# Two-layer mixer on one core: the recurrence placed between the coupling cycles, and window attention divided after the values instead of before

## The edit

Two things. The front part's order: the global network and the first two coupling cycles now stand at places 12 to 36, the recurrence at 37 to 50 (the end of the first local layer's slots, its drain and its tail), the third cycle at 51 to 60, and all that follows is six places later. Since the cycles update `xn` in place, ScalarE first copies it to `xn1` for the recurrence's residual.

The window attention: TensorE turns the weights as they leave Exp. Their values product swaps its operands, so the result comes out by tokens; VectorE multiplies it by 1/sum, TensorE turns it by four transposes, and ScalarE copies it to `ff` from bank 0. GpSimd's multiplication is gone. The k projection goes ahead of the q projection, which waits for the copy of an earlier tile, and ScalarE asks for the table that holds both Ln and Exp ahead of `exps`.

```diff
-        CYCLE_0, SECOND, OUT0 = 25, 25 + 10 * CYCLES, 48 + 10 * CYCLES
+        WKV0 = 37
+        CYCLE_AT, SECOND, OUT0 = (17, 27, WKV0 + 14), WKV0 + 24, WKV0 + 47
...
@@ block0, the same on each engine, TensorE here @@
+                yield from network((0, 1))
+                for c in range(2):
+                    yield from place.until(WKV0 + c)
+                    pe.wait_ge(cycle[c].sem, cycle[c].at(b, 6))
                     product(w("wk"), z_c, c).then_inc(k_ps.sem, 1)
...
+                yield from network((2,))
...
@@ ScalarE, block0 @@
+                for c in range(2):
+                    yield from place.until(11 + c)
+                    act.wait_ge(xn_c.sem, xn_c.at(b, c + 1))
+                    fn(xn1[:, cols(c)], xn[:, cols(c)], ACT.Copy).then_inc(xn1_c.sem, 1)
...
@@ TensorE, layer_part @@
+                    mm(ps[:, 1, :], cols, wk, start=True, stop=True).then_inc(qk_tile.sem, 1)
+                    if i >= 3:
+                        pe.wait_ge(o_sb.sem, o_sb.at(li, i - 2))
                     mm(ps[:, 0, :], cols, wq, start=True, stop=True).then_inc(qk_tile.sem, 1)
-                    mm(ps[:, 1, :], cols, wk, start=True, stop=True).then_inc(qk_tile.sem, 1)
...
                 def turn_p(i):
-                    pe.wait_ge(p_norm.sem, p_norm.at(li, i + 1))
+                    pe.wait_ge(p_sb.sem, p_sb.at(li, i + 1))
...
-                            last = mm(ps[e * DH:(e + 1) * DH, 2, hp * P + u * DH:hp * P + (u + 1) * DH],
-                                      v_win[:, i, 2 * hp + e, :] if u else v_shift[:, shift_slot(i), 2 * hp + e, :],
-                                      p_turned[:, a, hp * P + u * DH:hp * P + (u + 1) * DH], start=True, stop=True)
+                            last = mm(ps[u * DH:(u + 1) * DH, 2, (2 * hp + e) * DH:(2 * hp + e + 1) * DH],
+                                      p_turned[:, a, hp * P + u * DH:hp * P + (u + 1) * DH],
+                                      v_win[:, i, 2 * hp + e, :] if u else v_shift[:, shift_slot(i), 2 * hp + e, :], start=True, stop=True)
                     last.then_inc(o_ps.sem, 1)
+                def turn_o(i):
+                    pe.wait_ge(rotated.sem, rotated.at(li, min(i + 3, NT)))
+                    pe.wait_ge(o_norm.sem, o_norm.at(li, i + 1))
+                    for hp in range(PAIRS):
+                        last = nc.tensor.transpose(ps[:, 0, hp * P:(hp + 1) * P], p_win[:, i % 2, hp * P:(hp + 1) * P], ident)
+                    last.then_inc(o_turned.sem, 1)
...
                     if n >= 2:
                         values(n - 2)
                     next(aside, None)
+                    if n >= 2:
+                        turn_o(n - 2)
@@ ScalarE, layer_part: take_o now also comes one place later in the slot @@
+                    act.wait_ge(o_turned.sem, o_turned.at(li, i + 1))
+                    fn(ff[:, :, i * P:(i + 1) * P], ps[:, 0, :].rearrange("p (h n) -> p h n", h=PAIRS), ACT.Copy).then_inc(o_sb.sem, 1)
                 def exps(i):
+                    tables(ACT.Ln)
                     act.wait_ge(s_sub.sem, s_sub.at(li, i + 1))
@@ VectorE, layer_part: outputs(n - 2) is called in slot n, after tops(n - 1) and one place @@
-                    nc.vector.reciprocal(rden[:, i % 2, :], den[:, i % 2, :]).then_inc(p_den.sem, 1)
+                    by_weight, by_head = den[:, i % 2, :].rearrange("p (a h) -> p a h", a=2), rden[:, i % 2, :].rearrange("p (h e) -> p e h", e=2)
+                    nc.vector.reciprocal(by_head[0:DH, :, :], by_weight[0:DH, :, :])
+                    for a in range(2):
+                        last = nc.vector.reciprocal(by_head[DH:P, 1 - a, :], by_weight[DH:P, a, :])
+                    last.then_inc(p_den.sem, 1)
+                def outputs(i):
+                    dve.wait_ge(p_den.sem, p_den.at(li, i + 1))
+                    dve.wait_ge(o_ps.sem, o_ps.at(li, i + 1))
+                    tt(by_row(p_win[:, i % 2, 0:INNER]), by_row(ps[:, 2, :]),
+                       rden[:, i % 2, :].rearrange("p (h u) -> p h u", u=1).broadcast_to((P, HEADS, DH)), ALU.mult).then_inc(o_norm.sem, 1)
@@ GpSimd @@
-                def weights(i):
-                    p = by_head(p_win[:, i % 2, :], P)
-                    pool.wait_ge(p_den.sem, p_den.at(li, i + 1))
-                    add(p, p, each(rden[:, i % 2, :], P), ALU.mult).then_inc(p_norm.sem, 1)
```

More of the change, by code:

```diff
@@ L241, in build @@
         hpad0 = sig("hpad0")
+        xn1_c = sig("xn1_c", 2)
         mix_a, mixed = sig("mix_a", 2), sig("mixed", 2)
@@ L394, in block0 @@
                     turn4(c, lambda i: xn_tt[:, i, :]).then_inc(xn_ps.sem, 1)
+                yield from place.until(12)
+                pe.wait_ge(xn_c.sem, xn_c.at(b, 2))
+                pe.wait_ge(mean_done.sem, mean_done.at(b, 1))
+                mm(ps[0:64, 7, 0:1], w("gc1"), mean_c[:, :], start=True, stop=True).then_inc(gc_ps.sem, 1)
+                yield from place.until(14)
+                pe.wait_ge(gc_sb.sem, gc_sb.at(b, 1))
+                mm(ps[:, 7, 1:2], w("gc2", 64), g1[0:64, :], start=True, stop=True).then_inc(gc_ps.sem, 1)
@@ new lines, in block0, with network @@
+                yield from place.until(16)
+                pe.wait_ge(gc_sb.sem, gc_sb.at(b, 2))
+                mm(ps[:, 7, 2:3], w("gc3", 32), g2[0:32, :], start=True, stop=True).then_inc(gc_ps.sem, 1)
+                def network(cycles):
+                    for cy in cycles:
+                        at = CYCLE_AT[cy]
+                        for c in range(2):
+                            yield from place.until(at + c)
+                            if cy == 2:
+                                pe.wait_ge(wkv[c].sem, wkv[c].at(b, 15))
+                            elif cy:
+                                pe.wait_ge(cycle[c].sem, cycle[c].at(b, 3 * cy))
+                            else:
+                                pe.wait_ge(xn_c.sem, xn_c.at(b, c + 1))
+                                pe.wait_ge(mixed.sem, mixed.at(b, c + 1))
+                                if c:
+                                    pe.wait_ge(gc_sb.sem, gc_sb.at(b, 3))
+                            product(w("cn1"), xn, c).then_inc(cn_ps.sem, 1)
+                        for c in range(2):
+                            yield from place.until(at + 2 + c)
+                            pe.wait_ge(cn_sb.sem, cn_sb.at(b, 8 * cy + c + 1))
+                            for q in range(2):
+                                lo = c * HALF + q * 256
+                                last = mm(ps[q * 64:(q + 1) * 64, 6 + c, 0:256], w("cn2"), k_c[:, lo:lo + 256], start=True, stop=True)
+                            last.then_inc(cn_ps.sem, 1)
+                        for c in range(2):
+                            yield from place.until(at + 4 + c)
+                            pe.wait_ge(cn_sb.sem, cn_sb.at(b, 8 * cy + 2 + c + 1))
+                            for h in range(2):
+                                at_p = c * 64 + h * 32
+                                last = mm(ps[at_p:at_p + 32, 6 + c, 256:HALF], cn3_low[:, :] if h else w("cn3")[:, 0:32],
+                                          v_c[:, c * 256:(c + 1) * 256], start=True, stop=True)
+                            last.then_inc(cn_ps.sem, 1)
+                        for c in range(2):
+                            yield from place.until(at + 6 + c)
+                            pe.wait_ge(cn_sb.sem, cn_sb.at(b, 8 * cy + 4 + c + 1))
+                            rows = slice(c * 64, (c + 1) * 64)
+                            for h in range(2):
+                                last = mm(ps[:, 6 + c, h * 256:(h + 1) * 256], cn4_half[rows, h, :], aa[rows, 0:256], start=True, stop=True)
+                            last.then_inc(cn_ps.sem, 1)
+                        for c in range(2):
+                            yield from place.until(at + 8 + c)
+                            pe.wait_ge(cn_sb.sem, cn_sb.at(b, 8 * cy + 6 + c + 1))
+                            product(twist, xn, c).then_inc(cn_ps.sem, 1)
@@ L404, in block0 @@
                 for c in range(2):
-                    yield from place.until(15 + c)
+                    yield from place.until(WKV0 + 4 + c)
                     pe.wait_ge(v_sb.sem, v_sb.at(b, c + 1))
                     product(w("wr"), z_c, c).then_inc(r_ps.sem, 1)
[L409 to L455, removed]
@@ L755, in block0 @@
                 for c in range(2):
-                    yield from place.until(12 + c)
+                    yield from place.until(11 + c)
+                    act.wait_ge(xn_c.sem, xn_c.at(b, c + 1))
+                    fn(xn1[:, cols(c)], xn[:, cols(c)], ACT.Copy).then_inc(xn1_c.sem, 1)
+                yield from place.until(13)
+                act.wait_ge(gc_ps.sem, gc_ps.at(b, 1))
+                fn(g1[0:64, :], ps[0:64, 7, 0:1], ACT.Gelu, bias=v("gc_b1", 64), scale=1.0 / T).then_inc(gc_sb.sem, 1)
@@ new lines, in block0, with network @@
+                yield from place.until(15)
```

(96 more changed lines are left out.)

45 lines of the change are left out of this document (10 added, 35 removed).

## The program it belongs to

```python
# layer 0, "front": both branches read the same normalised x
xn = layernorm(x)
h = ln1(xn);  z = h + (h - shift(h)) * ts
k, v, r = z @ Wk.T, z @ Wv.T, sigmoid(z @ Wr.T)
x1 = xn + r * wkv(u, k, v)          # running max, exp, log, scan over the tokens
s = x1 + sigmoid(..) * (relu(..)**2 @ Wcv)
gf = global_net(xn.mean(tokens))    # three small gelu layers
out = xn
for _ in range(3):                  # the coupling cycles
    tf = sigmoid(gelu(gelu(gelu(out@w1+b1)@w2+b2)@w3+b3)@w4+b4)
    out = out + (0.1 + ar*(0.7*gf + 0.3*tf - 0.5)*2) * twist(out)
x = x + s * silu(out)
# layer 1: a full attention on cos/sin of q and k, times silu of two local layers:
for l in range(2):
    h = shift_token(x)
    q, k, v = split(h @ wqkv)       # 8 heads of 64
    q, k = rotary(l2norm(q)*qs, l2norm(k)*ks)
    # windows of 64 queries against 128 keys: their own and the window before
    attn = softmax(where(mask, q @ k.T, -big))
    x = x + (attn @ v) @ wo
    x = x + mlp(layernorm(shift_token(x)))   # gelu-gated
```

## Baseline

| | before |
|---|---|
| time, median of 3 runs | 3392.9 us (3392.42 to 3395.39) |
| profiled execution: its time / its span | 3392.35 / 3390.5 us |
| TensorE matmul busy | 2495.8 us, 74% |
| TensorE weight load busy | 1405.7 us, 41% |
| VectorE busy | 2032.8 us, 60% |
| ScalarE busy | 1720.8 us, 51% |
| GpSimd busy | 885.9 us, 26% |
| granted TensorE clock, mean | 0.866 |
| chain that ended last | PE 41%, DVE 26%, issue 15%, ACT 14%, POOL 2% |

### Its profile

How to read it: one execution, slowest core, us unless ns; L and a number is a source line. 1 busy time by engine, 2 the same in 40 slices (tenths; PEclk the granted TensorE clock), 3 DMA queues, 4 the chain that set the end, 5 groups by cost and what they waited for, 6 DMA issues and landing times.

```text
span 3390.5 us, 42783 instructions
## 1 busy us (share of the span) xinstructions
PE 2495.8 (74%) x15888; PEld 1405.7 (41%) x15888; DVE 2032.8 (60%) x3331; ACT 1720.8 (51%) x2879; POOL 885.9 (26%) x452
## 2 busy tenths in 40 slices
PE   4676787776876777866778677786786867868776
PEld 2343343443534434444345343443444434444433
DVE  5457484664837658375583846738457384673564
ACT  4447364463644636356463554635645355553543
POOL 0024050231502315023240323303233032420432
PEclk8788898888988889888899788897888978889898
DMA  1000000000010000100101001010000100001010
GB/s 56 25 10 15 22 21 16 27 15 25 18 32 13 12 26 18 32 13 12 29 15 33 16 9 32 12 32 16 21 20 12 34 15 21 23 9 32 18 38 11
DMA packets 47157, 72.59 MB, mean 21 GB/s; under 512 B 6224, under 2 KB 22992, under 8 KB 46672
## 3 DMA queue, kind: packets, MB, share of 16 engines
q1 hardware_dynamic: 46928, 69.57, 7.9%
HBM read 33.90 MB, written 4.19 MB: 11 GB/s over the span
## 4 chain that ended last, share of the span: by engine, by line
PE 41%; DVE 26%; issue 15%; ACT 14%; POOL 2%; SPq 0%; DMA 0%; DVEq 0%; POOLq 0%; ACTq 0%
PE ps L526 6%; PE ps L669 4%; PE ps L385 4%; ACT big L725 4%; PE ps L642 3%; PE ps L610 3%; ACT L725 3%; PE ps L538 3%; PE ps L600 2%; PE ps L675 2%; DVE work L1266 2%; DVE big L1270 2%; PE ps L565 2%; DVE den L1290 2%; PE ps L566 2%
## 5 line engine op out<-in xcount | busy, mean ns | idle before, releaser
L725 ACT ACTIVATE big<-ps 128x512 f32<-128x512 f32 x896 | 492.0, 596 | 515.1 <-PE ps L600 212.6
L1393 POOL TENSOR_TENSOR work<-work,big 128x1024 f32<-128x1024 f32 x128 | 313.5, 2449 | 1515.2 <-DVE big L1270 1515.2
L1389 POOL TENSOR_TENSOR work<-work,rden 128x1024 f32<-128x1024 f32 x128 | 244.9, 1913 | 819.3 <-DVE rden L1292 819.3
L1290 DVE TENSOR_REDUCE den<-work 128x8 f32<-128x1024 f32 x128 | 155.6, 1216 | 292.7 <-ACT work L725 291.9
L600 PE MATMUL ps<-const,work 128*128 128x128 f32 x1024 | 169.3, 314 | 134.2 <-POOL work L1389 117.5
L1397 POOL TENSOR_TENSOR work<-work,rn 128x1024 f32<-128x1024 f32 x128 | 264.0, 2062 | 10.0
L1275 DVE TENSOR_REDUCE ssq<-big 128x16 f32<-128x1024 f32 x128 | 154.0, 1203 | 165.8 <-ACT big L725 165.8
L610 PE MATMUL ps<-big,v_shift 128*64 128x64 f32 x2048 | 181.4, 253 | 69.7 <-ACT big L725 69.7
L610 PEld LDWEIGHTS ps<-big,v_shift 128*64 128x64 f32 x2048 | 164.7, 166 | 136.3 <-issue 136.3
L385 PE MATMUL ps<-z_c,front_w 128*128 128x512 f32 x256 | 157.0, 723 | 80.5 <-DVE z_c L1178 42.4
L600 PEld LDWEIGHTS ps<-const,work 128*128 128x128 f32 x1024 | 135.8, 161 | 191.3 <-POOL work L1389 127.6
(11 more groups left out here) (215 smaller groups left out, 5310.8 us busy)
## 6 DMA issues: line engine op xcount, KB each, us to landing
v_shift<-v_win SPq DMA_DIRECT2D x240, 128.0 KB, 2.2
mlp_w<-in_mlps SPq DMA_DIRECT2D x16, 533.0 KB, 4.9
layer_w<-in_layers SPq DMA_DIRECT2D x32, 256.0 KB, 3.4
layer_w<-in_layers SPq DMA_DIRECT2D x16, 512.0 KB, 5.0
x_in<-in_x SPq DMA_DIRECT2D x8, 512.0 KB, 4.7
out<-work SPq DMA_DIRECT2D x8, 512.0 KB, 3.7
big<-in_table SPq DMA_DIRECT2D x1, 2048.0 KB, 9.9
front_w<-in_front SPq DMA_DIRECT2D x1, 1408.0 KB, 5.7
```

What stands on the lines that cost most here:

```text
L725: return nc.scalar.activation(out, in_, func, **more)
L1290: nc.vector.tensor_reduce(den[:, i % 2, :], by_row(p_win[:, i % 2, :]), axis=AX, op=ALU.add).then_inc(p_sum.sem, 1)
L1389: add(p, p, each(rden[:, i % 2, :], P), ALU.mult).then_inc(p_norm.sem, 1)
L1393: add(rot[:, i % 2, :], rot[:, i % 2, :], rot_sin, ALU.add).then_inc(rot_sum.sem, 1)
```

## Expected

The limiting engine was taken to vary by slot: VectorE full with the recurrence, TensorE and ScalarE busiest beside the coupling cycles. Terms -55 - 70 - 50 + 105 = -70 us gave 3322 us, range 3240 to 3400.

## On the chip

Run time went up by 0.51%.

The changed kernel took 3412.31 us (median of 5 runs, 3404.72 to 3413.32) against 3392.42 us before (median of 5 runs, 3390.95 to 3395.39): 1.0051 of the time, interval 1.0036 to 1.0065. It is slower by half a per cent, where 2% faster was forecast.

The account below looks back on a forecast made before the run.

Parts of the forecast that it names:

- The move: Recurrence moved into first local layer's drain: about five slots from some 17 to 14.5 us; over seven overlapped batches -55 us.
- Removing GpSimd's multiplication: Window attention: weights turned before division take 1.91 us of GpSimd off the path TensorE waited 117.5 us for; -70 us.
- The 30 waits: Window attention: TensorE's waits for GpSimd's multiplication, 117.5 us in all, in 30 of the slots.
- The way to the other side: Round trip stalls TensorE the full 190 us, removal pays about 60, move only fills drain: 3430 us; chance of slower 0.17.
- One table load fewer in each Gelu slot: ScalarE, slots with Gelu: one of three 1.28 us table loads spared, in perhaps 50 where ScalarE sets the pace; -50 us.
- the added round trip: Slot ends, window attention: multiply, four turns and copy stall TensorE 1.5 us in 128 tiles, a bit over half exposed; +105 us.

## Review

### Why the prediction was wrong

The forecast was 3322 us in a range of 3240 to 3400; measured were 3412.3. The main cause of the slowdown is the window attention's new path for the outputs. Alone it made the kernel 213 us slower (3604.97 against 3391.63 us); the recurrence's new place alone made it 191 us faster (3201.01 us), and the two nearly cancel. Much of the attention's loss hangs on one order on ScalarE, where the outputs' copy, now the end of a round trip over VectorE and TensorE, stands ahead of the next tile's Exp: with the copy issued behind that Exp, and the same instructions, the changed kernel fell from 3412.3 to 3256.9 us.

- **The move was forecast at -55 us and gave -191.** The mechanism was right: VectorE was the full engine in the slots with the recurrence (19.31 of 20.00 us), and it had room in the drain. The size was off. I took five slots from 17 to 14.5 us and let the drain and the tail give 4 us back. With the move alone the first layer's seven slot steps fell from 115.0 to 93.6 us (21 us a batch, not 12), and nothing was given back: the drain and tail behind them, with the recurrence's work in them, fell from 87.5 to 83.1 us. The second layer's steps took 4.2 us more, and its drain and tail with the next full attention 5.8 less, so a batch was 27.4 us shorter. VectorE's total also fell by 75 us (2032.8 to 1957.4) with the same instructions; fewer of its steps met GpSimd's tile operations, as the step that took 2.72 us beside one and 0.69 in its new place. With GpSimd's multiplication left out of the kernel before, another step that had run beside it fell from 2.00 to 0.43 us. The Trainium skill, in "SBUF — State Buffer", section "SBUF: two separate sides", says that VectorE and GpSimd share a port pair as an exclusive lock, for a VectorE operation with two SBUF inputs or in a 2-port mode, and that whoever comes second blocks for the whole instruction. The trace agrees: the step of 2.72 us has two SBUF inputs, and the step of 2.00 us ended just behind the multiplication of 1.96 us that it ran beside.
- **Removing GpSimd's multiplication was forecast at -70 us and gave -48.** With the multiplication left out of the kernel before and nothing in its place the time was 3344.1 us. TensorE's wait for it, 117.5 us, was no price: where it went, other waits remained, as I had said of ScalarE's copies, but too lightly. The 30 waits were not all of one kind either: the 16 in the drains made 106.6 of the 117.5 us, and 46.8 of the 47.8 us that the span lost came there. The slots ahead of the drains gained nothing. The way to the other side had this right: it let the removal pay only in the last batch and the drains, about 60 us.
- **One table load fewer in each Gelu slot, forecast at -50 us, was not measured apart.** The loads fell from 247 to 232, with 1.28 us each, so 19 us of ScalarE's time was spared in all. The move adds loads of its own (267 with the move alone), and against that the attention's change spares 35, or 45 us; at the recurrence's old place it spares 14. The forecast counted 50 of them on the path, more than there were in either order, and 50 loads of 1.28 us would be 64 us, not 50.
- **The step that failed: the added round trip was priced at +105 us, as a stall of TensorE of 1.5 us a tile, a bit over half of it exposed.** At the recurrence's old place it cost about 261 us, 213 net and the 48 that the removal gave by itself. The trip's own length was about right: in a slot of the last batch, where nothing runs aside, multiply and turns took 1.46 us. What failed is the stall and its place. I looked at the engine that executes the turns, and not at who stands behind the copy in another engine's order. ScalarE executes in order: the copy of tile n-2 was ahead of the Exp of tile n-1, and while it had waited only for the values product, it now waited for a product, a multiply and a turn. In the last batch's slots Exp began 1.9 us after its data were ready, where it had been 0.15 and 0.9 in turn, VectorE's sum waited for Exp, and VectorE's work on the next tile waited behind the sum. Over all tiles Exp began 4.0 us after its data, and 1.2 with the copy behind it. The Trainium skill's "TensorE: Matmul & The Clock Gate", section "Architectural detail: the array is 16× 32×32, not 1× 128×128", states that ScalarE's and VectorE's queues are strict FIFO. The trace agrees: ScalarE is idle for 3.27 us before the copy, with Exp's input ready for the last 1.4 of them. The kernel before issued copy and Exp in this order too, with Exp 2.4 us behind its data, and the reordering was not tried on its path; so how much of the 155 us undoes the loss, and how much the old path could have gained as well, is not shown.
- **The way to the other side that was named** had the round trip cost its full 190 us, and the move gain nothing, at 3430 us. The time is near, for other reasons: the trip cost more than the full sum, and the move gained. That is luck, and the sum behind it doesn't come out: 190 less 60 us on 3392 is 3522, and what brings it to 3430 isn't named.

The rest of the attention's loss was taken down by one more step and then left. With the turned outputs in a bank that the next q projection doesn't need, the time went from 3256.9 to 3221.4 us. That is still 20 us above the move alone, and which instructions make them stays open: the projections still follow the turns in TensorE's order, and VectorE does 1.0 us more a tile, a multiply and two more reciprocals. In the slots where nothing runs aside this added work is as large as what is left of the loss (9.8 us a slot against 8.9, with VectorE idle no longer than before), but it was not taken away in any run. At the recurrence's old place the late copy recovered 121 of the 213 us, and 92 us stayed; the other bank was not tried there.

### What to carry to other kernels

When a result gets a longer way home (another engine, another turn), look up what its consumer engine has queued behind it: the price is what waits behind the instruction that waits, beside the added work. Here, moving that one instruction behind the next independent one returned 155 us of 3412, and 121 of 3605 with the recurrence at its old place. A change made of two parts is worth timing in its parts: here +0.5% hid -5.6% and +6.3%. Work of a full engine was well placed in a stretch where that engine idled and GpSimd had nothing to do: it gained 191 us where a count of the slots had given 55.

### What the runs showed that was not expected

The total of the two parts was almost exactly additive (213 - 191 = 22 against 20 measured), but that is partly chance: by stage they don't add up, and with the copy behind Exp the attention's new path costs 56 us over the move alone and 92 us at the recurrence's old place. The first layer's drain, up to its last Exp, took 13.6 us more of VectorE's work at no cost, 26.0 against 27.1 us. And turning the outputs into another bank, which takes two waits off TensorE's order, left the slots of the last batch, where nothing runs aside, nearly the same (9.94 to 9.78 us) but made the whole 35.5 us shorter: these bare slots are a clean place to read a path, and no measure of what it costs where other work runs beside it.
